# Layer norm of x moved from VectorE's prologue into ScalarE's gaps in the adjacency build, with 16-bit edge fields and split edge loads

### What does this kernel compute?

```python
def _ngcf_conv(x, W1, W2, src, dst, n_nodes):
    ones = jnp.ones(src.shape[0], dtype=x.dtype)
    deg_out = jnp.clip(jax.ops.segment_sum(ones, src, num_segments=n_nodes), 1.0)
    deg_in = jnp.clip(jax.ops.segment_sum(ones, dst, num_segments=n_nodes), 1.0)
    norm = jax.lax.rsqrt(deg_out[src] * deg_in[dst])
    h_src = x[src]
    h_dst = x[dst]
    msg = (h_src @ W1 + h_src * h_dst @ W2) * norm[:, None]
    agg = jax.ops.segment_sum(msg, dst, num_segments=n_nodes)
    return x @ W1 + agg
...
    # _L0_gnn_ref: conv, relu, conv.  _L1_gnn_ref:
    deg = jax.ops.segment_sum(jnp.ones(dst.shape, dtype=features.dtype), dst, num_segments=N)
    hw = jnp.einsum('nd,rdf->rnf', features, weight_r)
    msg = hw[etype, src] / deg[dst][:, None]
    M = jax.ops.segment_sum(msg, dst, num_segments=N)
    updated = jax.nn.relu(c * features + (1.0 - c) * M)
    return jnp.where((deg > 0)[:, None], updated, features)
...
    h = jnp.maximum(_layernorm(x, axis=-1), 0.0)
    x = x + _L0_gnn_ref(h, src, dst, L0_gnn_W1_1, L0_gnn_W2_1, L0_gnn_W1_2, L0_gnn_W2_2)
    h = jnp.maximum(_layernorm(x, axis=-1), 0.0)
    x = x + _L1_gnn_ref(h, L1_gnn_weight_r, src, dst, edge_type_8)
```

### What was edited?

The fields become four of 16 bits (low part, high part, near destination, type) in place of three of fp32; TensorE combines them while it turns them, with identities times 49 and 392. The low one-hot gets runs of 4 pairs in place of 16, and one iota serves both one-hots. Each edge list is loaded as 96 rows, 15 rows and the tail, in place of 111 rows and the tail. The layer norm of x leaves VectorE's prologue: ScalarE does it within the build, with one 128x64 step after each of the first 147 group copies, one square root, and 49 scaled relus; VectorE makes the inverse roots between two batches.

```diff
-FIELDS = 3
+FIELDS = 4
+LOW, HIGH, NEAR, TYPE = range(FIELDS)
...
-    g.iota(m.iota_key[:, :, :], pattern=[[1, z.PCOLS], [0, RUN]], base=0, channel_multiplier=0, **small)
-    g.iota(m.iota_low[:, :, :], pattern=[[1, P], [0, TILES]], base=0, channel_multiplier=0, **small).then_inc(made, 1)
+    g.iota(m.iota_low[:, :, :], pattern=[[1, P], [0, RUN]], base=0, channel_multiplier=0, **small).then_inc(made, 1)
...
+    for i, by in enumerate((z.NB, z.R * z.NB)):
+        c.did(v.tensor_scalar(m.times[:, i, :], m.ident[0:z.PB, 0:z.PB], float(by), None, ALU.mult))
...
-        field = sb("edge_field", [z.Q, z.QE, FIELDS], F32)
+        field = sb("edge_field", [z.Q, z.QE, FIELDS], BF16)
...
+                even = (z.Q - 1) // 16 * 16
...
-                    sp.dma_start(t[0:z.Q - 1, :], body).then_inc(s, 16)
+                    sp.dma_start(t[0:even, :], rows[0:even, :]).then_inc(s, 16)
+                    sp.dma_start(t[even:z.Q - 1, :], rows[even:z.Q - 1, :]).then_inc(s, 16)
                     sp.dma_start(t[z.Q - 1:z.Q, 0:rem], tail).then_inc(s, 16)
...
-                c.did(v.tensor_copy(field[:, :, 0], low_i[:, :]))
-                c.did(v.scalar_tensor_tensor(out=field[:, :, 1], in0=near_i, scalar=float(z.NB), in1=high_i[:, :],
-                                             op0=ALU.mult, op1=ALU.add))
-                v.wait_ge(et_in, 32)
-                c.did(v.scalar_tensor_tensor(out=typed[:, :], in0=near_i, scalar=float(z.R), in1=et_i[:, :],
-                                             op0=ALU.mult, op1=ALU.add))
-                c.wait()
-                c.did(v.scalar_tensor_tensor(out=field[:, :, 2], in0=typed[:, :], scalar=float(z.NB), in1=high_i[:, :],
-                                             op0=ALU.mult, op1=ALU.add))
+                c.did(v.tensor_copy(field[:, :, LOW], low_i[:, :]))
+                c.did(v.tensor_copy(field[:, :, HIGH], high_i[:, :]))
+                c.did(v.tensor_copy(field[:, :, NEAR], near_i))
+                v.wait_ge(et_in, 48)
+                c.did(v.tensor_copy(field[:, :, TYPE], et_i[:, :]))
...
-                place_some(4, 8)
-                v.wait_ge(x_in, 32)
-                layernorm_start(v, c, z, m, m.x[:, :, :], m.h[:, :, :], m.s[:, :, :], m.stat, 1)
-                place_some(8, len(turns))
-                layernorm_end(v, c, z, m, m.h[:, :, :], m.stat, 1)
+                place_some(4, len(turns))
...
+        def norm_step(a, n):
+
+            b, phase = divmod(n, 3)
+            mean, var = m.stat[:, 0, b:b + 1], m.stat[:, 1, b:b + 1]
+            if phase == 0:
+                ins = a.activation(squares[:, 0, :], m.x[:, b, :], ACT.Copy, scale=-1.0 / z.D, accum_out=mean)
+            else:
+                a.wait_ge(normed, n)
+                if phase == 1:
+                    ins = a.activation(m.h[:, b, :], m.x[:, b, :], ACT.Identity, bias=mean)
+                else:
+                    ins = a.activation(squares[:, 1, :], m.h[:, b, :], ACT.Square, scale=z.D ** -0.5, accum_out=var)
+            ins.then_inc(normed, 1)
+
+        def norm_root(a):
+            a.wait_ge(m.square, 1)
+            a.activation(m.stat[:, 2, :], m.stat[:, 1, :], ACT.Sqrt).then_inc(m.root, 1)
+
+        def norm_place(a, b):
+            a.wait_ge(rstd_made, 1)
+            a.activation(m.h[:, b, :], m.h[:, b, :], ACT.Relu, scale=m.stat[:, 2, b:b + 1]).then_inc(placed, 1)
...
                     for n in range(z.PAIRS // TILES):
+                        if n * TILES // GROUP_PAIRS == STATS + FACTORS - STATS % 2:
+                            norm_variance(v, c)
+                        if n * TILES // GROUP_PAIRS == STATS + 3 * FACTORS - STATS % 2:
+                            norm_factors(v, c)
...
-                        v.tensor_tensor(low[:, n % 2, :, :], m.iota_low[:, :, :],
-                                        bcast(m.pair_low[:, at], 1, [P, P, TILES]), ALU.is_equal)
-                        shape = [P, TILES // RUN, z.PCOLS, RUN]
-                        v.tensor_tensor(keys[:, n % 2, :, :, :], bcast(m.iota_key[:, :, :], 1, shape),
-                                        bcast(m.build_key[:, at].rearrange("p (c j) -> p c j", j=RUN), 2, shape),
-                                        ALU.is_equal).then_inc(hots, 1)
+                        for k, (hot, field, cols) in enumerate(((low, m.pair_low, P), (keys, m.build_key, z.PCOLS))):
+                            shape = [P, TILES // RUN, cols, RUN]
+                            ins = v.tensor_tensor(hot[:, n % 2, :, :, :], bcast(m.iota_low[:, 0:cols, :], 1, shape),
+                                                  bcast(field[:, at].rearrange("p (c j) -> p c j", j=RUN), 2, shape),
+                                                  ALU.is_equal)
+                        ins.then_inc(hots, 1)
...
-                        for f in range(FIELDS if b >= z.PAIR_BLOCK else FIELDS - 1):
-                            cols = slice(f * z.PB, (f + 1) * z.PB)
-                            mm = t.matmul(turn[b % 2][:, cols], m.got[0:z.PB, at + f:at + P * FIELDS:FIELDS],
-                                          m.ident[0:z.PB, 0:z.PB], start=True, stop=(f == 0))
-                            if f > 0:
-                                mm = t.matmul(turn[b % 2][:, cols], m.ones_row[0:1, :],
-                                              m.pair_off[0:1, f - 1, odd:odd + z.PB], start=False, stop=True)
+                        one, by_block, by_types = m.ident16[0:z.PB, 0:z.PB], m.times[:, 0, :], m.times[:, 1, :]
+                        turns = [((LOW, one),), ((HIGH, one), (NEAR, by_block))]
+                        if b >= z.PAIR_BLOCK:
+                            turns.append(((HIGH, one), (TYPE, by_block), (NEAR, by_types)))
+                        for k, parts in enumerate(turns):
+                            out = turn[b % 2][:, k * z.PB:(k + 1) * z.PB]
+                            for n, (f, factor) in enumerate(parts):
+                                mm = t.matmul(out, m.got[0:z.PB, at + f:at + P * FIELDS:FIELDS], factor,
+                                              start=(n == 0), stop=(k == 0))
+                            if k > 0:
+                                mm = t.matmul(out, m.by_row[0:1, k - 1, :], m.pair_off[0:1, odd:odd + z.PB],
+                                              start=False, stop=True)
...
                         a.wait_ge(group_made, g + 1)
                         a.copy(a_buf[:, q, :].rearrange("p (c k) -> p c k", c=2), bank[g % 2][:, :, 0:z.KEYS]
                                ).then_inc(copied, 1)
+                        if g < STATS:
+                            norm_step(a, g)
+                        if g == STATS + 2 * FACTORS:
+                            norm_root(a)
+                        if 0 <= g - (STATS + 4 * FACTORS) < z.NB:
+                            norm_place(a, g - (STATS + 4 * FACTORS))
```

More of the change, by code:

```diff
@@ L123, in bcast @@
     return ap.unsqueeze(axis).broadcast_to(shape)
-def layernorm_start(v, c, z, m, src, dst, work, stat, times):
-    full = [P, z.NB, z.D]
-    mean, var, rstd, t = (stat[:, i, :] for i in range(4))
-    c.wait()
[L133 to L145, removed]
 def layernorm_end(v, c, z, m, dst, stat, times):
@@ L180, in patterns_for_all, with constants_for_all @@
     g.iota(m.iota_pair[:, :], pattern=[[z.KEYS, 2], [1, z.NB], [z.NB, z.R]], base=0, channel_multiplier=0, **small)
-    g.iota(m.iota_key[:, :, :], pattern=[[1, z.PCOLS], [0, RUN]], base=0, channel_multiplier=0, **small)
-    g.iota(m.iota_low[:, :, :], pattern=[[1, P], [0, TILES]], base=0, channel_multiplier=0, **small).then_inc(made, 1)
-def constants_for_all(v, c, m, made):
+    g.iota(m.iota_low[:, :, :], pattern=[[1, P], [0, RUN]], base=0, channel_multiplier=0, **small).then_inc(made, 1)
+def constants_for_all(v, c, z, m, made):
     c.did(v.memset(m.zeros[:, :], 0.0))
     c.did(v.memset(m.ones[:, :], 1.0))
-    c.did(v.memset(m.ones_row[:, :], 1.0))
     c.did(v.memset(m.unscale[0:P // 2, :], 1.0 / H_SCALE))
@@ L221, in prepare @@
         high_i, low_i = sb("src_high", edge, I32), sb("src_low", edge, I32)
-        field = sb("edge_field", [z.Q, z.QE, FIELDS], F32)
+        field = sb("edge_field", [z.Q, z.QE, FIELDS], BF16)
         dst, src, idx = sb("dst_f", edge, F32), sb("src_f", edge, F32), sb("row_f", edge, F32)
         centre = sb("centre", edge, F32)
-        near_i, typed = idx[:, :].bitcast(I32), src
+        near_i = idx[:, :].bitcast(I32)
         heads = z.QE // PAIR_ROW
@@ L236, in prepare @@
         bad1 = sb("bad1", [P, 1], F32)
-        pad = sb("pad", [16, P // 16, FIELDS], F32)
+        pad = sb("pad", [16, P // 16, FIELDS], BF16)
         turn = [ps(f"turn{i}", [P, BANK]) for i in range(4)]
@@ L245, in _ @@
                 sp.wait_ge(padded, 1)
+                even = (z.Q - 1) // 16 * 16
                 for ap, t, s in ((d.dst, dst_i, dst_in), (d.src, src_i, src_in), (d.etype, et_i, et_in)):
```

(72 more changed lines are left out.)

### What did one profiled run look like?

One profiled execution on the slowest core, in us unless ns is written; L12 is line 12 of the kernel. 1 busy time (PEld: TensorE's weight loads), 2 busy tenths in 40 slices (PEclk: granted clock), 3 DMA queues, 4 the chain that ended last, 5 costly groups with the idle time before them and its releaser, 6 DMA issues. The chain is left out here.

```text
span 2557.2 us, 60847 instructions
## 1 busy us (share of the span) xinstructions
PE 2374.0 (93%) x22392; PEld 1964.0 (77%) x22392; DVE 1489.1 (58%) x3017; ACT 1422.3 (56%) x2078; POOL 982.7 (38%) x960
## 2 busy tenths in 40 slices
PE   1499999999899889987989999999999999999997
PEld 1388888887899889985347777777777777777776
DVE  5888877776211230017466666666666666666664
ACT  0166665565100020002468888888888888888884
POOL 1200000000000000000047777777777777777770
PEclk9699998998999879995579999999999999999997
DMA  3144443333999469961631111111111111111111
GB/s 106 44 174 170 167 172 144 152 142 152 348 359 363 162 266 351 362 253 57 251 122 50 49 49 49 49 49 49 49 50 49 50 48 50 49 50 49 50 49 33
DMA packets 75745, 334.67 MB, mean 131 GB/s; under 512 B 26422, under 2 KB 28742, under 8 KB 63014
## 3 DMA queue, kind: packets, MB, share of 16 engines
q1 hardware_dynamic: 41610, 268.14, 27.1%
q0 software_dynamic: 31024, 63.60, 9.7%
q10 hardware_dynamic: 3036, 1.93, 0.4%
HBM read 225.22 MB, written 108.38 MB: 130 GB/s over the span
## 5 line engine op out<-in xcount | busy, mean ns | idle before, releaser
L1280 POOL DMA_INDIRECT gathered_rows<-relation_rows,row_index x896 | 925.0, 1032 | 1053.3 <-issue 1053.3
L1397 PE MATMUL pair_bank<-general_hot_relation,src_index 128*128 128x392 bf16 x1824 | 473.6, 342 | 10.8 <-DVE general_hot_relation L1305 10.1
L828 PE MATMUL sums<-parts,a_in 128*128 128x193 bf16 x4802 | 427.5, 250 | 34.8 <-DMA a_in<-adjacency 31.6
L828 PEld LDWEIGHTS sums<-parts,a_in 128*128 128x128 bf16 x4802 | 418.6, 142 | 44.0 <-DMA a_in<-adjacency 20.3
L565 ACT CAST a_buf<-pair 128x784 bf16<-128x784 f32 x392 | 318.3, 812 | 193.3 <-PE pair L531 190.0
L1215 ACT CAST pair_fields<-pair_bank 128x784 f16<-128x784 f32 x456 | 337.8, 816 | 146.9 <-PE pair_bank L1397 146.9
L1215 ACT CAST s<-pair_bank 128x784 f16<-128x784 f32 x456 | 337.6, 816 | 75.3 <-PE pair_bank L1397 75.3
L531 PE MATMUL pair<-key_hot_buf,low_hot_buf 128*128 128x98 bf16 x3136 | 362.2, 274 | 0.9 <-DVE key_hot_buf L484 0.9
L531 PEld LDWEIGHTS pair<-key_hot_buf,low_hot_buf 128*128 128x128 bf16 x3136 | 325.7, 148 | 47.1 <-issue 12.9
L1215 ACT CAST unit_a<-pair_bank 128x784 f16<-128x784 f32 x456 | 332.1, 816 | 0.0
L1305 DVE TENSOR_SCALAR general_hot_relation<-iota_pair,pair_keys 128x784 bf16<-128x784 f16 x912 | 324.9, 418 | 0.1
(11 more groups left out here) (203 smaller groups left out, 2885.8 us busy)
## 6 DMA issues: line engine op xcount, KB each, us to landing
a_in<-adjacency SPq DMA_DIRECT2D x98, 1568.0 KB, 8.5
adjacency<-a_buf SPq DMA_DIRECT2D x98, 784.0 KB, 3.3
relation_rows<-tab SPq DMA_DIRECT2D x7, 2048.0 KB, 6.6
gathered_rows<-relation_rows,row_index POOLq DMA_INDIRECT x896
relation_rows<-tab SPq DMA_DIRECT2D x7, 1536.0 KB, 5.3
edge_fields<-edge_field SPq DMA_DIRECT2D x1, 2352.0 KB, 10.6
out<-s SPq DMA_DIRECT2D x1, 1536.0 KB
pair_fields<-edge_fields,pair_row POOLq DMA_INDIRECT x49, 2.7
```

Of the source, the lines that this page charges most:

```text
L828: mm = t.matmul(bank[u][:, 0:cols], a_in[:, u, k::z.NB], m.parts[:, k, :], start=(k == 0), stop=(k == z.NB - 1))
L1280: g.indirect_dma_start(rows[:, k, j, :], None, table, bass.IndirectOffsetOnAxis(ap=m.row_index[:, at:at + 1], axis=0)).then_inc(rows_in[k] ...
L1397: mm = t.matmul(pair_bank[n % 2][:, c, 0:z.KEYS], low[:, n // BATCH % DEPTH, :, n % BATCH], keys[n // BATCH % DEPTH][:, n % BATCH, c * z.K ...
```

### How long did it take before?

| what | value |
|---|---|
| time before, median of 3 runs | 2560.47 us (2558.93 to 2565.07) |
| the profiled execution's own time | 2558.96 us |
| its span | 2557.2 us, mean granted TensorE clock 0.927 |
| busy in the span: PE, DVE, ACT, POOL | 93%, 58%, 56%, 38% |
| build, VectorE for 16 pairs: one-hot of the low part (L481), of the key (L484) | 1225 ns, 968 ns |
| build, ScalarE's copy of a group (L565) x392 | 812 ns |
| build, placing of a block's low parts (L551): length, distance to the start of the next instruction | 0.22 us, 0.10 us |
| build, TensorE from the start of one turning of fields to the pairs after it: two fields, three fields | 1.20 us (309.08 to 310.28), 2.05 us (450.51 to 452.56) |
| build, TensorE from the pairs of a group to those of the next | 1.09 us (453.70 to 454.79) |
| granted clock in 190 to 300 us, 300 to 400, 400 to 500, 500 to 600 | 1.00, 0.95, 0.91, 0.90 |

### What did the forecast say?

It took the prologue as bound by arriving edge lists, then VectorE, and the build by TensorE with VectorE just behind. Lists, norm, build and ScalarE's cost gave 2560 - 21 - 21 - 45 + 7 = 2480 us, between 2456 and 2504.

### Faster or slower?

Run time went down by 4.1%.

The change takes the kernel from 2559.7 to 2455.6 us (medians of 4 runs of each, 2555.51 to 2565.07 and 2453.38 to 2457.6). The ratio is 0.9592 with a 95% interval of 0.9572 to 0.9612: 104 us less.

The account below looks back on a forecast made before the run.

Parts of the forecast that it names:

- Some 10 us of it is lost in coupling: Build: VectorE's 8.8 us a block lies just under TensorE's 9.1, so some 10 of 55 us saved are lost, leaving 45.
- The low one-hot in runs of 4 should cost the same: Build: the low one-hot's new layout, in runs of 4 pairs, was to cost the same as before.
- Turning itself: Build, TensorE: bf16 turning takes 0.32 and 0.64 us for 1.20 and 2.05, saving 27 x 0.88 + 22 x 1.41 = 55 us.
- The norm: Prologue: 21 us of VectorE's norm work go; ScalarE's 147 steps, the root and its table load are allowed 7 us.
- The lists: Prologue: 96 rows use all DMA engines, lists arrive by about 14 us, pair one-hots start near 20, saving 21 us.
- forecast -42: Ahead of the build: 21 us saved by the lists and 21 us by the norm.
- -45 and +7: Build: 45 us saved by bf16 turning after the coupling loss, 7 us added for ScalarE's norm steps, root and table load.
- The strongest way to a slower kernel: Build: steps hold ScalarE over 0.9 us, 147 groups lose 0.65 us each, 95 us in all: about 2575 us; slower: chance 0.02.

### Why was the prediction right in direction and too small?

The forecast was 2480 us (2456 to 2504), the measurement 2455.6: 104 us less than before where 80 were forecast, just outside the range.

**The main cause of the gain** is the turning of the gathered edge fields on TensorE in the build, by products with an identity. In 16 bits it takes 0.35 us in each of 27 blocks with two fields and 0.69 in each of 22 with three, in place of 1.20 and 2.05, and TensorE is what the build waits for. With only the fp32 fields put back the kernel took 2513.2 us, 60.7 more, and its build 59.3 us more. The rest came from moving the norm of x off VectorE (with it put back: 2469.2 us, 16.7 more), from loading the lists in 96 rows and the remainder (111 rows put back: 2469.7 us, 17.2 more), and from the shorter runs of the low one-hot (runs of 16 put back: 2464.0 us, 11.5 more). The four differences add up to 106 us, against 104 measured for all at once. By the stages of the traces, which are the finer measure, they are 59.4, 14.8, 14.4 and 8.1 us, 97 in all, against 103.6. Part of the rest is the 16-bit fields ahead of the build, which one difference alone does not show: with the late lists put back the pair one-hots start at 38.65 us, and at 41.07 in the kernel before.

**What the forecast missed** lies in the build, where 38 us less were forecast and 66.7 measured: 10 us taken off for a coupling that cost nothing, 11 us of clock without a term, and 8 us of faster weight loads taken as nothing. Ahead of the build it promised 5 us too many, and by that luck the total is only 24 us off.

**"Some 10 us of it is lost in coupling": wrong.** The step read VectorE's 8.8 us of one-hots a block, just under TensorE's 9.1, as a loss to come. In the build of the kernel after, TensorE's matmuls waited 0.3 us for VectorE and 1.7 us for ScalarE, and VectorE waited 36 us for TensorE. VectorE has two buffers to fill, and the slower engine alone set the pace. The block times say the same: before, a two-field block took 10.10 us, which less the 0.85 us saved in turning is 9.25, and with the old layout of the low one-hot put back it took 9.24. The forecast's own 9.1 us for such a block was 0.1 too low, so that the 9.05 measured with everything changed agrees with it only by chance.

**The clock of the three-field blocks had no term in the sum.** The profile before shows 1.00, 0.95, 0.91 and 0.90 in the stretches of the build, and a three-field block took 10.95 us at full clock but 11.44 in the mean of 14. That is 0.49 x 22 = 11 us, which the change gave back, since the clock stays at 1.00 with 0.69 us of turning. What counts is how long this narrow work (products of 64 columns) lasts, and not that it is fp32: with the bf16 products of the third field made five times over, so that the turning is 2.08 us long, the clock fell to 0.50 behind a turning, was 0.90 to 0.93 over the three-field half, and the build took 38.1 us more, where 22 x 1.39 = 31 us were added as work. The Trainium skill, page "TensorE: Matmul & The Clock Gate", section "HAM oscillation — how this bites in real kernels", puts such falls down to waits in which TensorE idles. No such wait is recorded in the traces here: TensorE's matmuls show as busy in 130.00 of 130.00 us at a clock of 0.89, so a profile without a gap is no sign that the engine keeps its clock. The ends of matmuls are modelled in the profile, so idle moments too short for it to show are not ruled out.

**"The low one-hot in runs of 4 should cost the same": wrong.** That held for VectorE, which writes it (1226 ns against 1225), but not for TensorE, which reads it as weights. In runs of 16 the weights of a product lie 32 bytes apart, in runs of 4 they lie 8 apart, and a load takes 148 or 116 ns. With runs of 16 put back a block took 9.24 and not 9.05 us, and the build 8.1 us more. The forecast priced the layout only for the engine that writes it.

**Turning itself: right.** Savings of 0.88 and 1.41 us a block were forecast; 0.85 and 1.36 were measured, 53 us for 55. The 0.08 us a bf16 product behind them was an estimate without a row; four products took 0.35 us and eight 0.69, 0.09 each.

**The norm: right.** 21 us of VectorE were forecast to go, and 21.0 went. ScalarE's steps, the root and the table load were allowed 7 us and cost 6.3. Of that 3.5 us come in the build, and 2.8 between the end of the prologue and the first pair product, where a table load now stands in front of ScalarE's first copy of turned fields: it starts 3.3 us after TensorE begins to turn them, and 0.5 us with the norm put back on VectorE. The load's own row is 1.28 us; no row shows what fills the other 1.5.

**The lists: right in mechanism, 4 us off in size.** 111 rows kept 0.19 of the 16 DMA engines busy at about 80 GB/s; 96 rows had 0.95 of them busy at 207. The Trainium skill, page "DMA: Bandwidth & Descriptors", section "Why a DMA increments its semaphore by 16 and not by 1", says that a transfer is spread over the largest number of engines up to 16 that divides its outer size, which is 3 for 111 rows and 16 for 96. The trace agrees: 0.19 x 16 is 3. The pair one-hots started 17.3 us earlier and not 21, mainly because a cast of the fields into bf16 at every fourth place took 2.2 us where 1.4 had been taken from the fp32 cast of before: 0.8 x 4 = 3.2 us.

Put together: ahead of the build -36.9 us (forecast -42, with the table load counted elsewhere), in the build -66.7 (forecast -38: -45 and +7). Nothing was found behind the build.

**The strongest way to a slower kernel** was that ScalarE's small steps hold up its copies by over 0.9 us each. A step took 0.26 to 0.36 us, and 0.20 more where an accumulator was read, and most of it fell into the gap before the next copy: a two-field block grew from 9.05 to 9.15 us.

### What carries over to other kernels?

When an engine sets the pace of a loop, short odd jobs on it (here a turning of 1.2 to 2 us in a block of 10) are worth their full length, and the idle time of the others costs nothing until it is used up. Before pricing such a job, compare the granted clock of stretches with and without it: a block at 11.44 us where the same work took 10.95 at full clock is time that a shorter job also gives back. A layout that one engine writes and another reads has two prices, and the reader's is found in its own rows.

### What did the runs show of the hardware that was not expected?

- The granted clock fell to its lower level (0.50, 1.2 GHz) while the profile showed no idle time of TensorE's matmuls, behind 2.1 us of products of 64 columns that use 64 rows or one row of the array. It fell for fp32 and for bf16 alike, in most blocks with 2.05 us of them, while past the first 20 us of the build the clock was 1.00 in the two-field blocks with 1.20 us in fp32 and in all blocks with 0.69 us or less in bf16. Why some of the long ones escaped (10.78 against 11.66 us) was not tried.
- A load of 128x128 bf16 weights took 148 ns with its elements 32 bytes apart and 116 ns with 8 bytes, and a group of 8 such products with two degree products 1.10 against 1.07 us.
- Writing a cast of 112x1792 int32 values as bf16 at every fourth place took 2.2 us, and as fp32 at every third place 1.38 us.
